# Start of a fused attention and feed-forward layer: the second block's rows transposed on TensorE, the value weight wv10 held for the first keys

## The chip, the cores and the metric

One Trainium2 chip, all eight NeuronCores of it. Each core works alone on four sequences of the batch of 32. The metric is the device time of the slowest core, in microseconds (us).

## The reference

One pre-layernorm transformer layer over x of 32 x 2048 x 1024 (float32), 16 heads of 64:

```
x = x + attn(layernorm(x))      # qkv = h @ attn_w.T + b; a key k meets the queries q >= k
                                # softmax over the keys of q.k / 8; out = probs @ v; out @ out_w.T + out_b
x = x + ffn(layernorm(x))       # s = h @ Win + bin        (64 features)
                                # g = sum over 16 of relu(s * W1 + b1) * W2 + b2
                                # out = g @ Wout + bout    (64 -> 1024)
```

## The kernel before

**Blocks and stages.** A core's 4 x 2048 tokens are cut into blocks of 512 tokens, four row tiles of 128 each. Stage i makes the projections of block i and the attention of a block whose keys are there. The name of a step carries its stage i and its tile or unit: LX loads a row tile of x, LS, LR and LN are the layernorm (statistics on VectorE, the root on ScalarE, the scaling on VectorE), then the normalised tile of 128 tokens x 1024 features is turned so that features lie on the partitions. V(i,t,r) is a value projection of tile t for eight heads r (8 matmuls with the weight wv), QK(i,u,0) and QK(i,u,1) are the queries and keys of the head pair u (8 matmuls each with wqk of that pair). IN(i,u,b) moves the queries and keys by DMA into s_qx and s_k; the scores S of a burst read both. E is the exponential on ScalarE, with a triangular mask on GpSimd where a tile meets the diagonal, A is probabilities x values, CT the DMA transpose of the attention's output.

**How a tile is turned.** In stage 0 each tile is turned on TensorE (step PT, line 1101): eight 128 x 128 transposes against the unit matrix s_unit into a PSUM bank, and one ScalarE copy (line 1313) out of it to s_ct[1]. From stage 1 on the tiles are turned by DMA (step T1, line 964, issued by SyncE from s_xln to s_xlnT). The matrix s_unit lies in the key staging buffer s_kst[1].

**The order.** A planner in Python, class Plan, plays the kernel through with costs written by hand and emits one list of steps; every engine walks this list in order and waits on semaphores. The planner's costs of a DMA only set the place of the steps, not their run time. TensorE's optional work stands in a list and is taken in that order as soon as its inputs are due. Where the planner finds TensorE idle, it puts a filler matmul (step H, line 1040).

**The weights.** GpSimd issues the weights (lines 1350 to 1367) in the order wv00 wv01 wqk0 wqk1 wqk2 wqk3 wv10 wv11 wqk4 wqk5 wqk6 wqk7 ow00 ow01 ow10 ow11 rows ffn; each is 128 partitions, stored as bfloat16. The first digit of wv and ow is the half of the heads or columns, the second the half of the rows. Both halves of one share a semaphore, so that one can only wait for both. Weight number a waits, from the fourth on, for

```
before = WEIGHTS[a - 2]
w.wait_ge(*landed(WEIGHTS[a - 3] if before in ("wv10", "ow00", "ow10") else before))
```

SyncE issues all other loads, the stores, IN, and every DMA transpose, in one order.

## Time and profile before

| | |
|---|---|
| median of 3 timed runs | 1782.77 us (1778.16 to 1819.32) |
| the profiled execution, its own time | 1770.3 us |
| its span on the slowest core (1 and 3) | 1768.7 us |
| its span on the other cores | 1755.2 to 1767.2 us |
| busy on the slowest core: TensorE, ScalarE, VectorE, GpSimd | 94%, 68%, 58%, 29% |

The span is from a core's first to its last instruction; 1.6 us of the profiled execution's time lie outside it. The profiled execution is faster than each of the three timed runs. Times inside the trace count from the start of the span.

### The profile page before, as it was taken

The numbers are of one execution on the slowest core, as the hardware profiler recorded it, in microseconds if no ns is written. First come the engines' busy times: TensorE is split into PE (matmuls) and PEld (weight loads), VectorE is DVE, ScalarE is ACT, GpSimd is POOL, SyncE is SP. The second block draws the span as 40 slices with busy tenths as digits, with TensorE's granted clock in tenths as the row PEclk, the third lists the DMA queues.
The fourth block names the chain that finished last, engine by engine and source line by source line (L and its number), as shares of the span: only waits on it lengthen the run. The fifth ranks groups of instructions, "written<-read, shape, count | busy, mean of one in ns | idle before, by whom it ended". The sixth has DMA issues, their size and how long they took to land.

```text
span 1768.7 us, 41456 instructions; the slowest of 8 cores (1755.2 to 1768.7 us)
## 1 busy us (share of the span) xinstructions
PE 1662.0 (94%) x15838; PEld 784.9 (44%) x15838; DVE 1017.5 (58%) x1991; ACT 1197.3 (68%) x1548; POOL 506.0 (29%) x666
## 2 busy tenths in 40 slices
PE   7789999999999999999999999999999999999787
PEld 3334444444444444444444444445444445455342
DVE  4355837455477755637457673744556746625476
ACT  1225778889735577888853577889944768899852
POOL 1334232311422432131232423131121232131270
PEclk9899999999999999999999999999999999999999
DMA  8985354442444744344343634443254444323343
GB/s 153 161 153 129 87 134 116 132 79 64 132 100 149 141 141 83 68 133 109 119 89 96 173 80 138 114 132 70 67 148 103 115 138 100 105 70 67 106 115 124
DMA packets 334628, 200.36 MB, mean 113 GB/s; under 512 B 289887, under 2 KB 306271, under 8 KB 334432
## 3 DMA queue, kind: packets, MB, share of 16 engines
q1 hardware_dynamic: 328688, 188.71, 41.9%
q0 software_dynamic: 4656, 8.92, 3.6%
q8 instruction: 127, 2.08, 0.5%
q14 instruction: 69, 0.57, 0.1%
q10 hardware_dynamic: 1088, 0.09, 0.0%
HBM read 87.13 MB, written 33.55 MB: 68 GB/s over the span
## 4 chain that ended last, share of the span: by engine, by line
PE 61%; DVE 11%; DMA 8%; SPq 7%; ACT 7%; issue 5%; POOL 1%; DVEq 0%; ACTq 0%; POOLq 0%
PE psF L1021 26%; PE psS L1065 12%; PE psO L1089 12%; PE psS L1021 10%; ACT s_probs L1310 4%; SPq L996 3%; DVE s_st L1220 3%; DVE s_xr L1256 3%; ACT s_ct L1332 2%; DVE s_xln L1243 2%; DMA s_xl<-x 2%; DMA s_xlnT<-s_xln 1%; SPq L983 1%; DMA s_ct<-s_xln 1%; DMA s_xr<-x 1%
## 5 line engine op out<-in xcount | busy, mean ns | idle before, releaser
L1310 ACT ACTIVATE s_probs<-psS 128x1024 bf16<-128x1024 f32 (+2 forms) x1256 | 1070.7, 913 | 421.2 <-PE psS L1065 389.0
L1388 POOL TENSOR_TENSOR s_probs<-s_probs,s_tril 128x256 bf16<-128x256 bf16 x512 | 347.1, 697 | 1126.1 <-ACT s_probs L1310 1124.3
L1089 PEld LDWEIGHTS psO<-s_v,s_probs 128*128 128x128 bf16 x8704 | 322.2, 98 | 179.9 <-issue 105.9
L1089 PE MATMUL psO<-s_v,s_probs 128*128 128x65 bf16 x8704 | 369.0, 194 | 15.8 <-DVE s_combn L1209 12.4
L1065 PE MATMUL psS<-s_q,s_k 64*128 64x512 bf16 (+3 forms) x1296 | 346.2, 349 | 18.5 <-ACT s_probs L1310 10.0
L1065 PE MATMUL psS<-s_qx,s_k 64*128 64x512 bf16 (+3 forms) x1296 | 345.9, 349 | 9.8 <-ACT s_probs L1310 6.5
L1021 PE MATMUL psF<-s_xlnT,s_wqk 128*128 128x512 bf16 x1280 | 319.7, 382 | 3.8 <-DVE s_kst L1175 2.2
L1021 PE MATMUL psF<-s_ow,s_ct 128*128 128x512 bf16 x712 | 179.7, 383 | 8.6 <-DVE s_xr L1256 7.0
L1021 PE MATMUL psF<-s_wv,s_xlnT 128*128 128x512 bf16 x656 | 164.6, 382 | 6.1 <-DMA s_xlnT<-s_xln 3.9
L1021 PEld LDWEIGHTS psF<-s_xlnT,s_wqk 128*128 128x128 bf16 x1280 | 110.8, 98 | 126.9 <-issue 17.8
L1065 PEld LDWEIGHTS psS<-s_q,s_k 64*128 64x128 bf16 x1296 | 93.9, 93 | 146.8 <-issue 68.4
L1021 PE MATMUL psS<-s_xlnT,s_wqk 128*128 128x512 bf16 x640 | 155.6, 380 | 2.5 <-ACT s_probs L1310 1.5
L1396 POOL TENSOR_TENSOR s_xr<-s_xr,s_ob 128x512 f32<-128x512 f32 x120 | 136.6, 1162 | 55.2 <-DMA s_xr<-x 55.2
L1065 PEld LDWEIGHTS psS<-s_qx,s_k 64*128 64x128 bf16 x1296 | 92.7, 93 | 125.0 <-issue 57.5
L1175 DVE TENSOR_SCALAR s_q<-psF,s_bqk 128x512 bf16<-128x512 f32 x81 | 60.6, 748 | 129.9 <-PE psF L1021 129.9
L1256 DVE TENSOR_TENSOR s_xr<-psF,s_xr 128x512 f32<-128x512 f32 x140 | 95.2, 680 | 58.6 <-PE psF L1021 40.2
L1184 DVE CAST s_v<-psF 128x512 bf16<-128x512 f32 x85 | 58.8, 691 | 109.6 <-PE psF L1021 109.4
L1209 DVE TENSOR_TENSOR s_combn<-psO,s_rc 128x256 bf16<-128x256 f32 (+1 forms) x272 | 111.2, 409 | 15.9 <-DMA s_ct<-s_combn 6.2
L1175 DVE TENSOR_SCALAR s_kst<-psF,s_bqk 128x512 bf16<-128x512 f32 x81 | 60.6, 748 | 97.6 <-PE psF L1021 97.5
L1332 ACT ACTIVATE s_ct<-s_xln,s_b,s_w 128x512 bf16<-128x512 f32 (+1 forms) x136 | 101.0, 804 | 10.1 <-DVE s_xln L1262 10.1
L1205 DVE RECIPROCAL s_rc<-psO 128x4 f32<-128x4 f32 (+1 forms) x272 | 47.3, 174 | 99.4 <-PE psO L1089 98.6
L1220 DVE BATCH_NORM_STATS2 s_st<-s_xl 128x6 f32<-128x512 f32 x132 | 83.9, 677 | 21.0 <-DMA s_xl<-x 20.9
(100 smaller groups left out, 1238.8 us busy)
## 6 DMA issues: line engine op xcount, KB each, us to landing
s_xl<-x SPq DMA_DIRECT2D x66, 512.0 KB, 4.5
s_xr<-x SPq DMA_DIRECT2D x62, 512.0 KB, 5.7
out<-s_xr SPq DMA_DIRECT2D x60, 512.0 KB, 3.2
s_qx<-s_q SPq DMA_DIRECT2D x256, 64.0 KB, 2.0
s_k<-s_kst SPq DMA_DIRECT2D x512, 32.0 KB, 1.9
s_wqk<-wqk_p POOLq DMA_DIRECT2D x8, 512.0 KB, 7.7
s_ct<-s_combn SPq DMA_TRANSPOSE x136, 2.3
s_wv<-wv_r POOLq DMA_DIRECT2D x4, 512.0 KB, 10.3
```

Source lines behind the costliest of these rows:

```text
L1021: mm = e.matmul(psF[f][0:rows, 0:mv.shape[-1]], lhs(c), mv, start=c == 0, stop=c == 7, skip_group_check=True)
L1065: mm = e.matmul(psS[:, o:o + nq], s_k[lo:lo + 64, ko:ko + 128], q[lo:lo + 64, u * QB + q0:u * QB + q0 + nq], start=True, stop=True, skip_g ...
L1089: mm = e.matmul(psO[:, k * 65:(k + 1) * 65], P[:, o:o + 128], s_v[:, (kt * NH + at.h) * 65:(kt * NH + at.h + 1) * 65], start=opening, stop ...
L1175: w.on(e.tensor_scalar(dst, psF[f], bias, None, ALU.add), *filled(key)).then_inc(free[f], 1)
L1184: w.on(e.tensor_copy(dst, src), *filled(key)).then_inc(free[f], 1)
L1209: w.on(e.tensor_tensor(dst, ov[:, :, 0:64], rc.broadcast_to([128, nt, 64]), ALU.mult), recipd, head + 1).then_inc(normed, 1)
L1220: e.bn_stats(s_st[a][:, b * 12 + h * 6:b * 12 + h * 6 + 6], src[:, h * 512:(h + 1) * 512]).then_inc(stat[a], 1)
L1256: w.on(e.tensor_tensor(xr, psF[bank[key]], xr, ALU.add), *filled(key)).then_inc(free[bank[key]], 1)
L1310: w.on(e.activation(s_probs[k % PB][:, c0:c1], psS[:, o + c0:o + c1], AF.Exp, bias=0.0, scale=0.125), scored, k + 1).then_inc(expd, 1)
L1332: e.activation(s_ct[made(i) % 2][:, a * QB + tk.start:a * QB + tk.stop], s_s[i][:, tk], AF.Relu, bias=s_b1[:, a:a + 1], scale=s_w1[:, a:a ...
L1388: made = w.on(e.tensor_tensor(dg, dg, tri, ALU.mult), expd, k + 1)
L1396: e.tensor_tensor(x, x, s_ob[:, c], ALU.add).then_inc(biased, 1)
```

## The change

It has four parts that reach the engines, and some costs of the planner.

- The four tiles of stage 1 are turned on TensorE too (PT(1,t)), copied by ScalarE to s_xlnT, and T1 begins with stage 2. The semaphore counts of the DMA transposes move down by one stage, and the layernorm tiles of stage 2 wait for the PTs of stage 1.
- s_unit moves from s_kst[1] to s_xln[1][1]. The second layernorm of stage 0 writes there, so it now waits for PT(1,3).
- The DMA of wv10 waits for the first pair's queries and keys (q_in[0] and k_in[0]).
- The wait of weight number a is written with AHEAD_BY = 2.
- In the planner a weight is taken to land later (3.4 + 4.0 us after its turn in place of 3.0 + 3.5), IN of stage 0 to take 4.5 us in place of 3.5, and 0.15 us are let go by ahead of the first scores. PT(1,t) stands first in the list of optional work behind the first phase.

```diff
+AHEAD_BY = 2
-                    self.fin[key] = self.weights_at + 3.5
+                    self.fin[key] = self.weights_at + 4.0
-            self.side("IN", "SP", ("IN", i, a, b), (key,), 2.6 if b else 1.2, 2.0 if i else 3.5)
+            self.side("IN", "SP", ("IN", i, a, b), (key,), 2.6 if b else 1.2, 2.0 if i else 4.5)
...
-            if i == 0:
+            if i <= 1:
                 continue
...
+                if i == 0:
+                    free += (("T1", 1, 3, 0),)
...
-            after = ((("LX", 0, 0, 0),), (("LX", 0, 1, 0),), (("LX", 0, 2, 0),))[k] if k < 3 else (("W", 0, k - 2, 0),)
+            after = ((("LX", 0, 0, 0),), (("LX", 0, 1, 0),), (("LX", 0, 2, 0),))[k] if k < 3 else (("W", 0, k - AHEAD_BY, 0),)
+            if name == "wv10":
+                after += (("in", ("QK", 0, 0, 1)),)
             self.side("W", "POOL", ("W", 0, k, 0), after, 2.0 if name == "rows" else 2.1 if name == "ffn" else 0.6,
-                      1.0 if name == "rows" else 3.0)
+                      1.0 if name == "rows" else 3.4)
...
+        for t in range(4):
+            self.chain("PT", 1, t, 0, (("LN", 1, 0, t),), mm=0.06)
         for u in range(1, 4):
             self.qk(0, u)
...
+            if n == 0:
+                self.now += 0.15
+                self.poll()
             self.add("S", bu.i, n)
...
-        s_unit = s_kst[1][:, 0:128]
+        s_unit = s_xln[1][1][:, 0:128]
...
-            if i:
-                w.wait_ge(xt_in[t % 2], 32 * (i - 1) + 16 * (t // 2 + 1))
+            if i >= 2:
+                w.wait_ge(xt_in[t % 2], 32 * (i - 2) + 16 * (t // 2 + 1))
             else:
-                out_of_psum(w, ("PT", 0, t, 0))
+                out_of_psum(w, ("PT", i, t, 0))
...
-                    w.wait_ge(xlnd[0], a + 1)
+                    w.wait_ge(xlnd[0], 4 * i + a + 1)
...
+                        if i == 0:
+                            psum_ready(w, ("PT", 1, 3, 0))
...
-                    elif i == 0 and b >= 2:
-                        psum_ready(w, ("PT", 0, b - 2, 0))
-                    elif i == 1 and b < 2:
-                        psum_ready(w, ("PT", 0, b + 2, 0))
+                    elif i <= 1 and b >= 2:
+                        psum_ready(w, ("PT", i, b - 2, 0))
+                    elif 1 <= i <= 2 and b < 2:
+                        psum_ready(w, ("PT", i - 1, b + 2, 0))
                     elif i:
-                        w.wait_ge(xt_in[b % 2], 32 * (i - 1) + 16 * (b // 2))
+                        w.wait_ge(xt_in[b % 2], 32 * (i - 2) + 16 * (b // 2))
...
-                    w.on(e.copy(token_cols(s_ct[1], a), psF[bank[s[:4]]].bitcast(BF16).rearrange(
+                    w.on(e.copy(token_cols(rows_buffer(i), a), psF[bank[s[:4]]].bitcast(BF16).rearrange(
...
-                        before = WEIGHTS[a - 2]
-                        w.wait_ge(*landed(WEIGHTS[a - 3] if before in ("wv10", "ow00", "ow10") else before))
+                        before = a - AHEAD_BY
+                        if WEIGHTS[before] in ("wv00", "wv10", "ow00", "ow10"):
+                            before -= 1
+                        if before > 0:
+                            w.wait_ge(*landed(WEIGHTS[before]))
+                    if WEIGHTS[a] == "wv10":
+                        w.wait_ge(q_in[0], 32)
+                        w.wait_ge(k_in[0], 64)
                     weights(WEIGHTS[a])
```

## Rows read from the trace of the kernel before

**Rows 1.** The page, busy time and share of the span, core 3.

```profile
PE 1662.0 (94%) x15838; PEld 784.9 (44%) x15838; DVE 1017.5 (58%) x1991; ACT 1197.3 (68%) x1548; POOL 506.0 (29%) x666
```

**Rows 2.** Span and mean granted TensorE clock of cores 3, 4 and 6.

```profile
core 3: 1768.7 us, clock 0.986
core 4: 1767.2 us, clock 0.984
...
core 6: 1755.2 us, clock 0.988
```

**Rows 3.** Busy time by stretch (header first): 20 to 140 us of cores 3, 4, 6.

```profile
core 3: us, PE busy (x) PEld busy (x) DVE busy (x) ACT busy (x) POOL busy (x), PEclk, DMA share, GB/s
20.00:140.00 120.00, 97.39 (x577) 42.41 (x578) 53.87 (x107) 26.97 (x38) 31.89 (x50) 0.91 0.84 148
...
20.00:140.00 120.00, 103.14 (x631) 45.19 (x632) 56.22 (x111) 29.42 (x42) 32.94 (x52) 0.90 0.86 149
...
20.00:140.00 120.00, 106.34 (x667) 47.44 (x678) 58.06 (x114) 32.24 (x45) 35.31 (x56) 0.94 0.83 163
```

**Rows 4.** TensorE's waits from 20 to 140 us, core 3: total, times, longest.

```profile
PE psS L1065 <- DMA s_k<-s_kst: 7.4, 1, 7.4
PE psS L1021 <- DMA s_wqk<-wqk_p: 4.2, 1, 4.2
PE psF L1021 <- DMA s_xlnT<-s_xln: 3.9, 1, 3.9
```

**Rows 5.** The same on core 4.

```profile
PE psS L1065 <- DMA s_k<-s_kst: 12.7, 2, 6.8
...
PE psF L1021 <- DMA s_xlnT<-s_xln: 1.5, 1, 1.5
```

**Rows 6.** The same on core 1.

```profile
PE psO L1089 <- DVE s_combn L1209: 7.3, 1, 7.3
```

**Rows 7.** Instructions in order of time, core 3: start, duration, [idle before <-releaser].

```profile
32.84 0.53 POOL L1353 DMA_DIRECT2D s_wv<-wv_r  x1 [3.85 <-DMA s_wqk<-wqk_p]
...
34.27 3.55 SPq L996 DMA_DIRECT2D s_k<-s_kst  x4
...
35.86 0.54 POOL L1350 DMA_DIRECT2D s_wqk<-wqk_p  x1
...
39.18 2.76 SPq L996 DMA_DIRECT2D s_k<-s_kst  x4
...
48.15 0.58 PE L1065 MATMUL psS<-s_q,s_k 64*128 64x512 bf16 x1 [7.41 <-DMA s_k<-s_kst]
...
49.33 2.74 PE L1021 MATMUL psF<-s_ct,s_wqk 128*128 128x512 bf16 x6
...
52.92 0.39 PE L1021 MATMUL psF<-s_wv,s_ct 128*128 128x512 bf16 x1 [0.60 <-DVE s_kst L1175]
...
57.02 0.47 PE L1089 MATMUL psO<-s_v,s_probs 128*128 128x65 bf16 x10
...
60.16 1.89 PE L1021 MATMUL psF<-s_wv,s_ct 128*128 128x512 bf16 x8
```

**Rows 8.** The chain that ended last, core 3: start, duration, what.

```profile
37.22 10.79 DMA s_k<-s_kst
```

**Rows 9.** The page's DMA issues, whole span: KB, median us to landing.

```profile
s_k<-s_kst SPq DMA_DIRECT2D x512, 32.0 KB, 1.9
```

**Rows 10.** DMA issues from 36 to 50 us, core 3.

```profile
s_wqk<-wqk_p POOLq DMA_DIRECT2D x1, 512.0 KB, 11.8
```

**Rows 11.** DMA from 65 to 80 us, core 3.

```profile
DMA packets 2501, 1.63 MB, mean 109 GB/s; under 512 B 2238, under 2 KB 2238, under 8 KB 2500
...
s_xlnT<-s_xln SPq DMA_TRANSPOSE x2, 10.4
```

**Rows 12.** Stage 0's transposes of one tile on TensorE, core 1.

```profile
12.76 0.61 PE L1101 MATMUL psS<-s_kst,s_xln 128*128 128x128 bf16 x8
```

**Rows 13.** VectorE's waits from 40 to 110 us, core 3: total, times, longest.

```profile
DVE s_st L1220 <- DMA s_xl<-x: 11.2, 2, 9.9
```

## The prediction

> **What bounds the kernel now.** The first view is the page's busy table: TensorE is busy 94% of the span and ScalarE 68% [rows 1], so the time is TensorE's work plus the moments in which it stands still. The second view is the busy time by stretch, because the change touches only the first two stages. From 20 to 140 us TensorE is busy for 97.4 us on core 3, 103.1 on core 4 and 106.3 on core 6 [rows 3]: it stands still for 22.6, 16.9 and 13.7 us. The third view is the list of spans: 1768.7, 1767.2 and 1755.2 us for the same cores [rows 2]. Span less standstill gives 1746.1, 1750.3 and 1741.5. So the cores differ mostly by what they lost at the start, and a microsecond of waiting taken out there should come out at the end nearly whole. There is no more to win than these 14 to 23 us, some 1% of the time; the reader should see that a measurement of this kernel, whose runs agree to about 2% of 1783 us, can hardly tell such a change from none.
>
> The fourth view says what TensorE waits for in that stretch. On core 3 it is the first keys, 7.4 us in one wait, a weight of queries and keys, 4.2 us, and the turned rows of stage 1, 3.9 us [rows 4]. Core 4 waits twice for keys, 12.7 us with 6.8 the longest, and 1.5 us for the turned rows [rows 5]. Core 1 has one more, 7.3 us, in which the probabilities' product waits for VectorE's s_combn [rows 6]; VectorE there waits for a CT transpose that SyncE issued late.
>
> **Part 1: wv10 held for the first keys.** In order of time on core 3 [rows 7]: GpSimd issues wv10 at 32.84 us, SyncE issues the first keys from 34.27 to 37.82, GpSimd wqk4 at 35.86, and the first scores start at 48.15 after 7.41 us of nothing, so that TensorE was free at 40.74. The keys are 4 x 32 KB and usually land in 1.9 us [rows 9]; here the last of them took 10.79 us [rows 8]. They share the DMA engines with three weights. With wv10 held, and wv11 and wqk4 behind it in GpSimd's order, only wqk3 is ahead of the keys, and it had landed by 35.86, since wqk4, issued then, stands behind a wait for it. Bounds of the landing are 1.9 and 10.8 us; I take 3, nearer to the free case since nothing large is left in flight. The keys are then there at 37.8 + 3 = 40.8, when TensorE is free: the gross gain is the 7.4 us (6 to 7 on the other cores).
>
> What is late next? The three weights now go out at about 41 us in place of 32.8 to 35.9. wqk4 took 11.8 us [rows 10] and so landed at 47.7; issued 5.1 us later it lands at 52.8. The value projections V(0,t,1) need wv10 and wv11, and TensorE came to them at 52.92 [rows 7]: no later than now. But until then it has little to do. Between 42 and 53 us stand the rest of QK(0,2,1), done before as well, the products of the first two heads at 0.47 us each [rows 7], and, if the second pair's keys are there, QK(0,3,1) at 1.7 us (8 matmuls span 1.89 with their overlap [rows 7]) and two more products. Those keys are issued from 39.18 to 41.94 [rows 7], that is, just as the three weights start. If they land as late as the first ones did, only 2 x 0.47 = 0.9 us is worked off ahead; if in 2 to 5 us, it is 0.9 + 1.7 + 0.9 = 3.6 us. I take 2.7, nearer to the upper end, because the issue of those keys begins 1.6 us before the weights'. The rest of the 7.4 us is spent in a later wait. To this comes the clock: the six matmuls behind the wait took 2.74 us [rows 7], 0.46 each against 0.22 in the run of eight, so the wait cost 1.4 us more than its length; planned fillers keep it up or don't (0 to 1.4, I take 0.8). **Part 1 gives 3.5 us, between 0.9 and 5.0.**
>
> On GpSimd, behind the held wv10 are wv11, wqk4 and the masks of the first probabilities. The masks need the same keys, so they lose nothing.
>
> **Part 2: four transposes from DMA to TensorE.** Added on TensorE: 4 tiles x 0.61 us [rows 12], 2.4 us, less overlap 2.0. Added on ScalarE: 4 copies of about a microsecond each; ScalarE is busy 27 to 32 of these 120 us [rows 3], hidden by that slack as long as no exponential stands right behind. Removed: four T1 on SyncE and the DMAs. Their direct price on TensorE is the wait for s_xlnT: 3.9 us on core 3, 1.5 on core 4 [rows 4, 5]. Their indirect price is the jam from 65 to 80 us: a mean of 109 GB/s, with two of these transposes taking 10.4 us to land in it [rows 11]; the 4.2 us wait for the weight on core 3 [rows 4] and the 7.3 us on core 1 [rows 6] lie there. It can be nothing (the weights and CT jam by themselves) up to all of both. I take all on cores 1 and 3, because no small transfer in these rows lands as slowly as those two transposes, and 2 of the 6 us of core 4's second wait for keys. Net: core 3 wins 3.9 + 4.2 - 2.0 = 6.1 us, core 4 wins 1.5 + 2.0 - 2.0 = 1.5 us. **The bounds are -2.0 + 1.5 = -0.5 and +10.**
>
> The DMA side can also be read by a rule. In the Trainium skill, Advanced Engine Details and Errata, X-Bar Transpose (TRN2), transpose DMAs are "as fast as regular DMAs". By that rule the four T1 are four ordinary small transfers and their removal frees next to nothing; the rows here show 10.4 us for them in the jam, but can't say who made the jam. That is the third rival below.
>
> **Part 3: two weights in flight.** Worked out, the new expression names the same predecessor as the old one for each weight: wv10, ow00 and ow10 already fell back by one, and wv00 is never two behind a waiting weight. So wqk4 still waits for wqk3 only, and goes out together with wv10 and wv11: three in flight as before. It costs and gives nothing at run time. Only the planner's costs move: scores of stage 0 are placed about 1 us later behind their keys, and work that needs weights later. This is inside the bounds above, plus 1 us either way for the rest of the plan, where steps may fall a little differently. s_unit's new place costs nothing: PT(1,3) stands ahead of the value projections of stage 1, and the layernorm that now waits for it comes behind the out projection of block 0, after them.
>
> **Sum.** Core 3: 3.5 + 6.1 = 9.6 us, to 1759. Core 4: 3.5 + 1.5 = 5.0 us, to 1762; it is now the slowest. So the slowest core goes from 1768.7 to about 1762, the profiled execution from 1770.3 to about 1763.5. It lies 12.5 us under the median of the timed runs, so on the median's scale the forecast is 1782.8 - 6.8 = 1776.
>
> **The rivals.** First, **the wait only moves**: the second pair's keys land 10.8 us after issue, part 1 is worth 0.9 us, and core 4 sets the end at 1767.2 - 2.4 = 1764.8: median 1779. For it speaks that the same three weights are released at the very moment when those keys are issued.
>
> Second, **TensorE meets late rows**, the case that ends slower. VectorE waited 11.2 us for rows of x, 9.9 of them for one tile [rows 13], and TensorE did not, since T1 was placed far behind. PT(1,t) stands first in the list and TensorE takes steps in order. If rows of stage 1 land as late as before while the plan counts on 5.5 us, the whole engine stands for up to 9.9 us. With 3.5 + 1.5 from above the balance is -4.9: 1775 profiled, median 1788. It decides when the rows come over 5 us later than planned. Against it: rows 2 and 3 of stage 1 are requested in the jam that part 2 should dissolve.
>
> Third, **the transposes weren't the jam**: part 2 gives 1.5 - 2.0 = -0.5 us and the other waits stay; core 3 then is at 1768.7 - 3.5 - 1.9 = 1763, core 4 at 1764: median 1778.
>
> Fourth, that **the change doesn't do what it says** holds for part 3 already; if it did hold back wqk4 until wv10 had landed, the pair 4 that it serves stands behind the four value projections (4 x 1.7 us) in the list, and the time would be the forecast's.
>
> **How the numbers follow.** Forecast 0.45, the wait only moves 0.2, the transposes weren't the jam 0.15, late rows 0.2. The range reaches from the upper bounds (5.0 + 10 less the 2 us by which another core takes over, and some spread of the runs: 1765) to the slow rival, 1788. None of the cases is 2% away (36 us), so within 2% gets 0.96, and each side 0.02 for a shifted plan or a disturbed measurement.
>
> **What would show it.** Part 1: the first scores at 41 to 42 us with no wait over 1.5 us for keys, wv10, wv11 and wqk4 issued right behind each other at about 41; if a wait for keys of several us stands at the second scores, the first rival holds. Part 2: no wait for s_xlnT before 140 us, PT(1,t) at 0.6 us a tile, more than 109 GB/s between 65 and 80 us, TensorE standing still for 12 to 15 us on core 3 from 20 to 140 us. A wait of TensorE at line 1101's transposes for s_xln is the second rival. A change of the span that doesn't match the standstill up to 140 us would prove the first step wrong: then it lies in the rest of the plan.

## The result and the profile after

The changed kernel takes 1789.2 us (median of 17 runs), the kernel before 1778.2 us in the same comparison. The ratio is 1.0055, with a 95% interval of 1.0037 to 1.0073: it is about 10 us slower. Forecast was 1776, in a range from 1765 to 1788. In some runs the cores of one die show a lower granted clock than the others, whatever the kernel; the ratios and the measure defined next leave such runs out.

A second measure is finer than the slowest core's time and is used below as **the loss**: the mean span over all eight cores and all compared runs of a kernel, less the same of the kernel before, run beside it. Its standard error is 0.5 to 1.6 us. For the changed kernel it is 1777.5 - 1765.3 = +12.2 us; there the spans of the kernel before are those run beside e1 to e4. In the other comparisons they average 1762.7 to 1764.4, so that losses of different comparisons can differ by 1 to 3 us for that reason alone.

The busy table of the page, after; it answers to [rows 1], but its core is 7:

```profile
PE 1682.3 (94%) x15889; PEld 795.1 (45%) x15889; DVE 1019.4 (57%) x1993; ACT 1198.0 (67%) x1550; POOL 506.2 (28%) x666
```

TensorE has 51 instructions more: the 32 transposes, and 19 fillers (matmuls whose result nobody reads, meant to keep the clock up). The list of spans and granted clocks, after; before they were 1768.7, 1767.2 and 1755.2 us for cores 3, 4 and 6 [rows 2]:

```profile
core 3: 1771.2 us, clock 0.985
core 4: 1783.7 us, clock 0.977
...
core 6: 1780.9 us, clock 0.978
core 7: 1786.0 us, clock 0.976
```

Core 3 lost 2.5 us, core 4 16.5 and core 6 25.7. Now the stretch from 20 to 140 us, in busy time by stretch (its header stands in [rows 3]), after, core 3 and then core 7:

```profile
20.00:140.00 120.00, 105.14 (x664) 48.34 (x663) 57.98 (x111) 30.51 (x42) 32.63 (x52) 0.94 0.79 140
```

```profile
20.00:140.00 120.00, 104.01 (x615) 47.78 (x616) 55.40 (x107) 29.34 (x40) 31.66 (x50) 0.87 0.77 137
```

On core 3 the standstill fell from 22.6 to 14.9 us, as forecast (12 to 15), and the span still grew. Over all eight cores the mean standstill in this stretch fell from 17.5 to 15.0 us, while the mean span of the same two profiles grew by 15.4 us. So standstill isn't what was lost. TensorE's waits in that stretch say what became of them (line, what was waited for, total, times, longest); after, core 3, against [rows 4]:

```profile
PE psS L1075 <- DMA s_k<-s_kst: 11.1, 4, 5.9
PE psF L1111 <- DVE s_xln L1255: 1.8, 1, 1.8
PE psS L1111 <- DVE s_xln L1255: 1.2, 1, 1.2
```

and core 7:

```profile
PE psS L1075 <- DMA s_k<-s_kst: 11.3, 4, 5.0
PE psF L1111 <- DVE s_xln L1255: 1.9, 2, 1.7
PE psF L1031 <- DMA s_wv<-wv_r: 1.7, 1, 1.7
```

On core 3 the single wait of 7.4 us for keys has become four waits with a sum of 11.1 us (over the eight cores the sum hardly moves, 10.0 before and 10.1 after). The waits for the turned rows and for the query and key weight are gone; in their place stand 3.0 us for the rows ahead of the transposes.

The instructions in order of time show where (after, core 7; start, duration, idle before, releaser; compare [rows 7]):

```profile
37.08 0.53 POOL L1365 DMA_DIRECT2D s_wv<-wv_r  x1 [8.57 <-DMA s_k<-s_kst]
...
39.64 0.39 PE L1075 MATMUL psS<-s_q,s_k 64*128 64x512 bf16 x1
...
44.91 0.37 PE L1075 MATMUL psS<-s_q,s_k 64*128 64x512 bf16 x1 [1.67 <-DMA s_k<-s_kst]
...
49.61 0.59 POOL L1365 DMA_DIRECT2D s_wv<-wv_r  x1
...
50.20 0.54 POOL L1362 DMA_DIRECT2D s_wqk<-wqk_p  x1
...
50.66 1.89 PE L1050 MATMUL psF<-s_ob 128*128 128x512 bf16 x8 [0.50 <-DVE s_kst L1185]
...
55.29 0.61 PE L1111 MATMUL psF<-s_xln 128*128 128x128 bf16 x8 [1.68 <-DVE s_xln L1255]
...
57.53 1.01 PE L1111 MATMUL psS<-s_xln 128*128 128x128 bf16 x8 [1.20 <-DVE s_xln L1255]
...
61.12 0.58 PE L1075 MATMUL psS<-s_q,s_k 64*128 64x512 bf16 x1 [1.72 <-DMA s_k<-s_kst]
...
62.85 1.90 PE L1031 MATMUL psF<-s_wv,s_ct 128*128 128x512 bf16 x4
...
87.59 0.58 PE L1075 MATMUL psS<-s_q,s_k 64*128 64x512 bf16 x1 [2.89 <-DMA s_k<-s_kst]
...
108.78 0.58 PE L1075 MATMUL psS<-s_q,s_k 64*128 64x512 bf16 x1 [5.02 <-DMA s_k<-s_kst]
```

The first scores start at 39.6 with no wait: that part works, even better than forecast. But wv11 and wqk4 don't go out behind wv10. They go out at 49.6 and 50.2 us, 12.5 us behind it and without any wait of their own, because in the order that the planner wrote for GpSimd six masked steps now stand between. Before, all three were next to each other, as the same view of the kernel before shows on core 7:

```profile
31.82 0.53 POOL L1353 DMA_DIRECT2D s_wv<-wv_r  x1 [2.59 <-DMA s_wqk<-wqk_p]
36.23 0.53 POOL L1353 DMA_DIRECT2D s_wv<-wv_r  x1 [3.88 <-DMA s_wqk<-wqk_p]
36.74 0.54 POOL L1350 DMA_DIRECT2D s_wqk<-wqk_p  x1
```

The value projections that need wv10 stand at 62.85 us; before they began at 52.92 on core 3 [rows 7], and on core 7 here:

```profile
52.55 0.61 PE L1021 MATMUL psF<-s_wv,s_ct 128*128 128x512 bf16 x1 [0.42 <-DVE s_kst L1175]
```

In the hole are eight fillers in a row (50.66).

**Where the time is lost** is seen from the start of ScalarE's k-th exponential, mean over the cores, after less before: -6.5 us at the first, -10.0 at the 10th (70 us), +2.0 at the 13th (85 us), +4.5 at the 31st (141 us), +4.2 at the 151st (290 us), +11.9 at the 1201st (1637 us). The 10 us by 70 us and the 12 behind them are mostly work put off, not time won and lost. Counted in the traces of core 7, TensorE has run 96 projection matmuls when the 10th exponential starts, and 152 before the change; when the 13th starts it is 176 against 184. The 56 put off are 12.3 us at 0.22 us each [rows 7], the 48 of them made up between the fourth and the fifth scores 10.6 us. The 31st exponential is nearly a fair place to compare: there the changed kernel has even 7 matmuls (1.5 us) more behind it, and is 4.5 us late. Another 7.7 us are lost behind 290 us, although the orders that the two plans write are the same from about 320 us of the plans' own clock on.

The page's row for the keys still reads 1.9 us to landing [rows 9]. Of the DMA from 65 to 80 us, core 3, after, against [rows 11]:

```profile
DMA packets 2029, 3.26 MB, mean 217 GB/s; under 512 B 1097, under 2 KB 1352, under 8 KB 2028
...
s_k<-s_kst SPq DMA_DIRECT2D x8, 32.0 KB, 7.3
```

The rate doubled there, as forecast, and the keys in it still take 7.3 us. But core 3 was the exception: in the same view of core 7 the mean is 206 GB/s before and 147 after, and over the eight cores it falls from 198 to 168.

### The profile page after: what moved, and what is told of

It is laid out like the page before. It is cut to its first block, busy times and chain, and to the rows that moved or that the text cites. A ratio compares the mean times of both kernels' runs of the same rounds, so it can differ in the third digit from the quotient of the medians.

```text
span 1786.0 us, 41557 instructions; the slowest of 8 cores (1770.2 to 1786.0 us)
## 1 busy us (share of the span) xinstructions
PE 1682.3 (94%) x15889; PEld 795.1 (45%) x15889; DVE 1019.4 (57%) x1993; ACT 1198.0 (67%) x1550; POOL 506.2 (28%) x666
## 4 chain that ended last, share of the span: by engine, by line
PE 61%; DVE 11%; DMA 8%; ACT 7%; SPq 6%; issue 5%; POOL 1%; DVEq 0%; ACTq 0%; POOLq 0%
PE psF L1031 25%; PE psO L1099 12%; PE psS L1075 12%; PE psS L1031 11%; ACT s_probs L1322 4%; SPq L1006 3%; DVE s_st L1230 3%; ACT s_ct L1344 2%; DVE s_xln L1255 2%; DVE s_xr L1268 2%; DMA s_k<-s_kst 2%; DMA s_ct<-s_xln 2%; DMA s_xl<-x 1%; DMA s_ct<-s_combn 1%; SPq L993 1%
## 5 line engine op out<-in xcount | busy, mean ns | idle before, releaser
L1099 PE MATMUL psO<-s_v,s_probs 128*128 128x65 bf16 x8704 | 372.3, 195 | 16.4 <-DVE s_combn L1219 12.2
L1031 PE MATMUL psF<-s_ow,s_ct 128*128 128x512 bf16 x704 | 180.1, 386 | 10.5 <-DVE s_xr L1268 8.5
L1031 PE MATMUL psS<-s_xlnT,s_wqk 128*128 128x512 bf16 x656 | 160.3, 381 | 2.1 <-ACT s_probs L1322 1.5
L1031 PE MATMUL psF<-s_wv,s_xlnT 128*128 128x512 bf16 x640 | 159.9, 380 | 2.4 <-DVE s_v L1194 1.0
L1031 PEld LDWEIGHTS psF<-s_ow,s_ct 128*128 128x128 bf16 x704 | 60.1, 99 | 80.3 <-issue 15.7
```

The lines of the kernel that those rows point to most:

```text
L1031: mm = e.matmul(psF[f][0:rows, 0:mv.shape[-1]], lhs(c), mv, start=c == 0, stop=c == 7, skip_group_check=True)
L1099: mm = e.matmul(psO[:, k * 65:(k + 1) * 65], P[:, o:o + 128], s_v[:, (kt * NH + at.h) * 65:(kt * NH + at.h + 1) * 65], start=opening, stop ...
```

## The experiments

Line numbers differ a little between kernels. For each stand the ratio with its interval and the loss as defined above; the table behind them has the waits.

**e1, the hold alone** (wait and plan; old costs, T1 of stage 1 by DMA).

```diff
+            if name == "wv10":
+                after += (("in", ("QK", 0, 0, 1)),)
...
+                    if WEIGHTS[a] == "wv10":
+                        w.wait_ge(q_in[0], 32)
+                        w.wait_ge(k_in[0], 64)
```

> The kernel before with only the hold of wv10 (the two waits, and the planner told of them); planner costs and transposes as before. Theory L (late weights): the hold moves wv11 and wqk4 behind six masks in GpSimd's order, so they go out some 12 us later than before; slower than before by 6 to 12 us, wv11 issued near 48 us, first scores near 40. Rival P (the transposes on TensorE are what costs): within 2 us of before. Rival C (the planner's new costs are what costs): within 2 us of before.

Measured: 1.004 [1.0014, 1.0066], loss +7.9 us. That is the size that theory L foresaw, but not its reason: TensorE's waits for weights haven't grown (2.5 us, 2.8 before, in the table), while those for the turned rows have, from 2.1 to 11.2 us.

**e2, the transposes alone** (all of the change but the hold and the planner's costs).

```diff
+        for t in range(4):
+            self.chain("PT", 1, t, 0, (("LN", 1, 0, t),), mm=0.06)
```

> The kernel before with only the four transposes of stage 1 on TensorE; no hold, planner costs as before. Theory L: faster by 1 to 6 us, since the waits for turned rows go and GpSimd's order of weights stays. Rival P: slower than before by 5 to 10 us. Rival C: within 2 us of before.

Measured: 1.0008 [0.9989, 1.0027], loss +2.6: theory L had it faster by 1 to 6 us, rival P slower by 5 to 10; it is nearest to rival C's 2 us either way. The wait for the turned rows is gone and another stands in its place. Instructions in order of time of this kernel, core 3:

```profile
77.55 3.24 SPq L1001 DMA_DIRECT2D s_k<-s_kst  x4
...
90.32 3.86 SPq L988 DMA_TRANSPOSE s_ct<-s_combn  x1
...
95.95 0.75 DVE L1180 TENSOR_SCALAR s_kst<-psS,s_bqk 128x512 bf16<-128x512 f32 x1 [5.05 <-DMA s_k<-s_kst]
...
96.76 3.60 PE L1026 MATMUL psS<-s_xlnT,s_wqk 128*128 128x512 bf16 x8 [9.87 <-DVE s_kst L1180]
96.78 2.56 SPq L1001 DMA_DIRECT2D s_k<-s_kst  x4
```

Of the DMA issues from 77 to 81 us, the same core:

```profile
s_k<-s_kst SPq DMA_DIRECT2D x4, 32.0 KB, 15.5
```

TensorE stands 9.87 us ahead of the same projections of stage 1, now for a bank of PSUM. VectorE couldn't empty it, since s_kst was still being read by four key transfers. SyncE had issued these from 77.55 to 80.79 us, ahead of the CT transpose at 90.32, and they took 15.5 us to land; the last one landed when VectorE's wait ended. So small transfers land as slowly here as in the jam of the kernel before, although no T1 of stage 1 is left. Over the eight cores TensorE's waits from 20 to 140 us sum to 19.9 us, and to 19.0 before.

**e3, the planner's costs alone.**

```diff
-                    self.fin[key] = self.weights_at + 3.5
+                    self.fin[key] = self.weights_at + 4.0
-            self.side("IN", "SP", ("IN", i, a, b), (key,), 2.6 if b else 1.2, 2.0 if i else 3.5)
+            self.side("IN", "SP", ("IN", i, a, b), (key,), 2.6 if b else 1.2, 2.0 if i else 4.5)
-                      1.0 if name == "rows" else 3.0)
+                      1.0 if name == "rows" else 3.4)
+            if n == 0:
+                self.now += 0.15
+                self.poll()
```

> The kernel before with only the planner's costs of the change (weights 3.4 + 4.0, the moves of stage 0 4.5, 0.15 ahead of the first scores). In GpSimd's order wqk4 then stands behind six masks, wv11 does not. Theory L: one of two weights late, slower by 1 to 6 us. Rival P: within 2 us. Rival C: slower by 6 to 10 us, as much as the whole change.

Measured: 0.9958 [0.9934, 0.9982], loss **-5.5**: faster than both kernels, the best of this study (1769.7 against 1776.3 us), which none of the three theories foresaw. The new costs do change what GpSimd does. Its DMA issues, core 7:

```profile
35.82 0.53 POOL L1356 DMA_DIRECT2D s_wv<-wv_r  x1 [3.54 <-DMA s_wqk<-wqk_p]
...
49.37 1.12 POOL L1353 DMA_DIRECT2D s_wqk<-wqk_p  x2
```

wqk4 falls behind the masks, to 49.4 us. Two weights in flight ahead of the first keys: it is the planner's order that brings this about, not the rewritten wait. How much of the 5.5 us this move is worth, e9 and e10 ask.

**e4, the changed kernel with wv11 and wqk4 put back right behind wv10** in GpSimd's order.

```diff
+        late = [s for s in self.steps if s.kind == "W" and WEIGHTS[s.a] in ('wv11', 'wqk4')]
+        rest = [s for s in self.steps if s not in late]
+        at = next(n for n, s in enumerate(rest) if s.kind == "W" and WEIGHTS[s.a] == 'wv10') + 1
+        self.steps = rest[:at] + late + rest[at:]
```

> The changed kernel with wv11 and wqk4 moved in GpSimd's order to right behind wv10, all else the same. Theory L: both go out at about 38 us, the value projections stop waiting, but TensorE's own order still has fillers up to them; it wins back 2 to 8 of the 10 us. Rivals P and C: within 2 us of the changed kernel, that is 8 to 12 us slower than before. By the prediction's first rival the second pair's keys would land late behind three weights, and the second scores wait several us.

Measured: 1.0062 [1.0033, 1.0091], loss +14.3, no help; theory L, which had 2 to 8 us won back, fails. With three weights released when the first keys land, the second keys wait behind them (TensorE's waits, core 0):

```profile
PE psS L1079 <- DMA s_k<-s_kst: 14.2, 3, 8.3
```

**e5, only the run-time wait**, the plan that of before.

```diff
+                    if WEIGHTS[a] == "wv10":
+                        w.wait_ge(q_in[0], 32)
+                        w.wait_ge(k_in[0], 64)
```

> The kernel before with only the two waits ahead of wv10 on GpSimd; the planner isn't told, so every engine's order is that of before and wv11 and wqk4 follow wv10 at once. This is what the prediction's part 1 was worked out for. Prediction: faster by 1 to 5 us, first scores at 41. Theory O (what costs is the order that the planner writes once it believes wv10 late): within 3 us of before, either side. Theory R (the late weights themselves cost): slower by 5 to 10 us, like the hold with its plan.

Measured: 1.002 [0.9987, 1.0052], loss +2.0. TensorE's waits, core 4, against [rows 5]:

```profile
PE psS L1065 <- DMA s_k<-s_kst: 11.6, 2, 9.0
PE psF L1021 <- DMA s_wv<-wv_r: 10.0, 2, 6.7
```

This is the prediction's first rival nearly as written, the wait only moves, and part of it moves to the value weight: over the eight cores the keys fall from 10.0 to 7.8 us and s_wv rises from 2.3 to 6.4. The expectations' theory O holds (within 3 us).

**e6, e7, e8, the three pairs** of costs, transposes and hold.

```diff
 e6, e7
-                    self.fin[key] = self.weights_at + 3.5
+                    self.fin[key] = self.weights_at + 4.0
...
 e6, e8
+            self.chain("PT", 1, t, 0, (("LN", 1, 0, t),), mm=0.06)
...
 e7, e8
+            if name == "wv10":
+                after += (("in", ("QK", 0, 0, 1)),)
...
+                        w.wait_ge(k_in[0], 64)
```

> The changed kernel without the hold (neither the waits nor the planner's knowledge of it). The means over the cores of the runs so far are before 1765, new costs only -5.5, transposes only +2.6, hold only +7.9, all three +12.2. If the parts add up: 2 to 4 us faster than before, and the whole change's excess over the sum, 7 us, lies with the hold. If the excess lies between the transposes and the costs: 3 to 6 us slower than before.

> The changed kernel without the transposes on TensorE. If the parts add up: 2 to 3 us slower than before. If the hold undoes what the costs win, since wv11 and wqk4 both stand behind the masks by either: 6 to 9 us slower, as with the hold alone.

> The changed kernel with the planner's old costs. If the parts add up: 10 to 11 us slower than before, as much as the whole change, which then owes nothing to the costs. If TensorE's transposes, first in the list, push the hold's late work further: 12 us or more.

Measured: e6 1.0001 [0.997, 1.0031], +0.4; e7 1.0027 [1.0, 1.0054], +5.0; e8 1.0064 [1.004, 1.0088], +12.4. Neither expectation of e6 and e7 holds: the parts don't add up. e8 is as its second expectation has it. With e1 to e3 and both kernels all eight combinations are timed. The hold adds 7.9 to none, 10.5 to costs, 9.8 to PT and 11.8 to both: **+10 on average**. The transposes add 2.6 to none, 4.5 to the hold, 5.9 to costs and 7.2 to both: **+5**. The costs add -5.5 to none, -2.9 to the hold, -2.2 to PT and -0.2 to both: **-2.7**. So the parts make each other worse. Alone they sum to 7.9 + 2.6 - 5.5 = +5.0 us, together they lose 12.2.

**e9, the kernel before with wqk4 behind the first masks; e10, e3 with wqk4 back behind wv11.**

```diff
 e9
+        masks = [n for n, s in enumerate(rest) if s.kind == "E" and self.bursts[s.a].slots[s.b].masks]
+        at = masks[2] + 1
 e10
+        at = next(n for n, s in enumerate(rest) if s.kind == "W" and WEIGHTS[s.a] == 'wv11') + 1
```

> The kernel before with one step moved: GpSimd issues wqk4 behind the masks of the first scores, as the planner with the new costs does; TensorE's order is that of before. Theory T (the new costs win because they leave two weights in flight ahead of the first keys in place of three): mean span 3 to 6 us below before, wait for the first keys 2 to 4 us shorter. Rival: the costs win by the order that they write on TensorE, and this kernel is within 1.5 us of before.

> The kernel with the new costs alone, and wqk4 put back right behind wv11, so that three are in flight. Theory T: the win of 5.5 us is gone to within 2 us of before. Rival (TensorE's order wins): still 4 to 6 us below before.

Measured: e9 0.9992 [0.9975, 1.0009], -2.8; e10 1.0011 [0.9985, 1.0037], -0.9. Both are nearer to theory T: the place of wqk4 is worth 2.8 us by e9 and 4.6 us by e10 against e3. What is left of e3's 5.5 us, if anything, lies in the orders of the other engines.

**e11, the changed kernel without 16 fillers** between the first scores and those of stage 1.

```diff
+        cut = next(n for n, s in enumerate(self.steps) if s.kind == "S" and s.i == 1)
+        self.steps = [s for n, s in enumerate(self.steps)
+                      if s.kind != "H" or n > cut or n < self.steps.index(next(t for t in self.steps if t.kind == "S"))]
```

> The changed kernel without its 16 filler matmuls between the first scores and the first scores of the second block. If the fillers delay real work: 2 to 5 us faster than the changed kernel. If they only fill time that waits would fill: same as the changed kernel within 1.5 us, or slower by 1 to 4 us as more stretches fall to half the clock.

Measured: 1.0034 [1.002, 1.0048], loss +4.9, 7.3 less than with them. Up to the 151st exponential it is as late as the changed kernel (+4.1 against +4.2): the fillers had filled waits (keys 10.1 us with them, 13.7 without, in the table). The 7.3 us come behind 290 us. Both expectations miss that, the one in size (2 to 5 us), the other in direction.

**e12, the hold in the planner alone**, with no wait in the kernel.

```diff
+            if name == "wv10":
+                after += (("in", ("QK", 0, 0, 1)),)
```

> The kernel before with the planner told of the hold but without the two waits on GpSimd: wv10 goes out at 32 us as before, wv11 and wqk4 behind six masks. The wait alone gave +2.0 us of mean span, wait and plan together +7.9. Theory O (the order costs): 5 to 8 us slower than before, though nothing waits for keys on GpSimd. Rival (the wait and the order cost only together): within 2 us of before.

Measured: 1.0063 [1.0041, 1.0085], loss +8.6, as much as e1. **The run-time wait isn't what costs; the order that the planner writes is.** TensorE's waits, core 7:

```profile
PE psS L1067 <- DMA s_k<-s_kst: 11.3, 3, 8.7
PE psS L1023 <- DMA s_xlnT<-s_xln: 11.0, 1, 11.0
```

and in order of time, the same core:

```profile
90.28 4.48 SPq L966 DMA_TRANSPOSE s_xlnT<-s_xln  x2
...
107.24 3.57 PE L1023 MATMUL psS<-s_xlnT,s_wqk 128*128 128x512 bf16 x8 [11.02 <-DMA s_xlnT<-s_xln]
```

The turned rows of stage 1 were waited for 1.7 us on this core before. The DMA issues from 88 to 96 us of the same core (KB each, median us to landing) say why it is 11 here:

```profile
s_ow<-ow_r POOLq DMA_DIRECT2D x2, 512.0 KB, 11.8
s_qx<-s_q SPq DMA_DIRECT2D x2, 64.0 KB, 6.1
s_k<-s_kst SPq DMA_DIRECT2D x2, 32.0 KB, 13.3
s_xlnT<-s_xln SPq DMA_TRANSPOSE x2, 12.9
```

The transposes, issued at 90.28 us together with two more weights, take 12.9 us to land, and so do keys (13.3). In the kernel before the same two transposes stand among fewer transfers (DMA issues from 84 to 102 us, core 7):

```profile
s_xlnT<-s_xln SPq DMA_TRANSPOSE x2, 5.0
```

On the other cores they take 4.0 to 5.4 us before and 6.1 to 15.8 us in e12.

**e13, the kernel before with 14 more fillers behind the one between first and fifth scores; e14, with the same 14 ahead of the first projections; e15, e12 without its 17 fillers.**

```diff
 e13, e14
+        self.steps = self.steps[:at] + [self.steps[at]] * 14 + self.steps[at:]
 e15
+        self.steps = [s for n, s in enumerate(self.steps) if s.kind != "H" or n > cut or n < first]
```

> The kernel before with 14 more fillers behind the one between the first and the fifth scores; nothing else moves. In the profile the changed kernel had 16 fillers there instead of 3, and without them it was 7.3 us quicker by mean span, a gain that arose only behind the 150th exponential. Theory A, fillers cost what they last (14 x 0.22 = 3.1 us): mean span 2 to 4 us over the kernel before, and the exponentials late by the same 3 us from about 60 us on to the end. Theory B, fillers at this place set off a later loss: mean span 6 to 10 us over, with the larger part arising behind 290 us. Theory C, fillers fill time in which TensorE would have stood anyway, and the loss lies in the order of the weights: mean span within 1.5 us of the kernel before.

> The kernel before with the same 14 fillers behind the last one ahead of the first projections, at about 17 us of the plan. Theory A: 0 to 3 us over the kernel before by mean span, less than with the fillers in the middle since TensorE waits for rows and weights there. Theory B, where any shift of TensorE's stream counts (its instructions lie elsewhere in the stream for all that follows), as in the middle: 6 to 10 us over. Theory C: within 1.5 us.

> The kernel before whose planner is told of the hold (no wait in the kernel), less the 17 fillers that this plan puts between the first scores and those of stage 1. With them it was 8.6 us over the kernel before by mean span. If the loss is the fillers', it is 0 to 3 us over; if it is the order of wv11, wqk4 and the value projections, 6 to 9 us over; if both share it, as in the changed kernel without its fillers (4.9 left of 12.2), 3 to 6 us over.

Measured: e13 1.0012 [0.9992, 1.0032], +2.3; e14 1.0025 [0.9999, 1.005], +0.5; e15 1.0095 [1.0073, 1.0117], +12.7. Fillers cost at most what they last (theory A) and little where TensorE waits anyway. Without them the held plan is worse by 4 us, not better, which no expectation of e15 had: they fill holes that the order makes (the 31st exponential is 9.6 us late with and without them), and the granted clock is higher with them. One less the granted clock, times the span, is 33.8 us in e15 against 26.1 before, and 28.9 in e12 against 27.3. No late loss is set off by fillers alone, so e11's late gain isn't explained by them.

**e16 to e18, whose order?** e16 is e12 with wv11 to wqk7 at the places among the masks that they have before; e17 is e12 with wv11 and wqk4 alone put back; e18 is the kernel before with wv11 and wqk4 behind the first three masked steps.

```diff
 e16
+        behind = {"wv11": 0, "wqk4": 0, "wqk5": 4, "wqk6": 6, "wqk7": 9, "ow00": 9}
 e17
+        late = [s for s in self.steps if s.kind == "W" and WEIGHTS[s.a] in ('wv11', 'wqk4')]
+        at = next(n for n, s in enumerate(rest) if s.kind == "W" and WEIGHTS[s.a] == 'wv10') + 1
+        self.steps = rest[:at] + late + rest[at:]
 e18
+        at = masks[2] + 1
+        self.steps = rest[:at] + late + rest[at:]
```

> The kernel whose planner is told of the hold (no wait in it), but GpSimd takes wv11, wqk4, wqk5, wqk6 and wqk7 at the places among the masks that they had before; TensorE's, ScalarE's and VectorE's orders are those of the held plan. The held plan alone was 8.6 us over the kernel before by mean span. If GpSimd's late place of the weights makes the loss, 0 to 3 us over. If the order that the planner gave TensorE makes it (value projections and the next heads' keys put off because the weights are believed late), 7 to 12 us over, with the fifth scores as late as in the held plan.

> As the run before it, but only wv11 and wqk4 go back to their old place, behind wv10; wqk5 to wqk7 stay behind the masks. If wv11 and wqk4 matter, as that run; if the later weights do, 7 to 10 us over; if TensorE's order does, both are 7 to 12 us over.

> The kernel before, in which GpSimd takes wv11 and wqk4 behind its first three masked steps, wqk5 right behind them; TensorE's order is that of before, with the value projections where they were. If GpSimd's place makes the loss, 5 to 12 us over the kernel before, in waits of TensorE for s_wv. If TensorE's order makes it, -3 to +3 us: first keys a few us earlier, a wait for s_wv of the same size.

Measured: e16 1.0092 [1.0067, 1.0118], **+17.3**; e17 1.006 [1.0038, 1.0082], +9.7; e18 1.0032 [1.0003, 1.0061], +5.6. With GpSimd's order as before and the other engines' as under the hold, the loss doesn't fall but doubles. TensorE's waits of e16, core 7:

```profile
PE psS L1036 <- DMA s_xlnT<-s_xln: 16.3, 1, 16.3
PE psS L1080 <- DMA s_k<-s_kst: 11.6, 3, 4.9
```

Core 7 is an extreme here: over the eight cores the wait for the turned rows is 8.2 us, less than e12's 9.3, the waits sum to 29.4 us (25.3 in e12), and no single one explains the doubling. The other way round, in e18, it is the value weight on the same core:

```profile
PE psF L1026 <- DMA s_wv<-wv_r: 13.0, 2, 9.6
PE psS L1070 <- DMA s_k<-s_kst: 12.0, 2, 11.5
```

At the 31st exponential (141 us) e12 is 9.6 us late, e16 17.8, e17 10.7 and e18 2.3. So in this stretch the order on the engines other than GpSimd carries the greater part of the hold's loss, wherever the weights stand. Late weights by themselves have a share too: e18 loses 5.6 us, in waits for s_wv, as its expectation for GpSimd's place said (5 to 12 us), though its weights stand behind three masked steps and e12's behind six.

**The ledger of 20 to 140 us,** from one profiled execution of each kernel. Waits of TensorE, us, each the mean over the eight cores of the totals in the view of its waits; the fillers there; and how late the 31st exponential (141 us) is.

| kernel | keys | turned rows, or rows for PT | weights | all | fillers | 31st exp. | loss |
|---|---|---|---|---|---|---|---|
| before | 10.0 | 2.1 | 2.8 | 19.0 | 3 | 0 | 0 |
| after | 10.1 | 3.0 | 0.9 | 15.0 | 18 | +4.5 | +12.2 |
| e1 hold | 9.5 | 11.2 | 2.5 | 26.9 | 17 | +12.0 | +7.9 |
| e2 PT | 5.6 | 0.4 | 2.0 | 19.9 | 1 | +1.7 | +2.6 |
| e3 costs | 5.9 | 6.0 | 2.0 | 16.0 | 13 | -0.3 | -5.5 |
| e7 costs, hold | 12.0 | 0.1 | 1.0 | 16.9 | 27 | +4.9 | +5.0 |
| e8 hold, PT | 7.4 | 0.4 | 2.6 | 18.2 | 15 | +5.4 | +12.4 |
| e11 | 13.7 | 4.1 | 0.9 | 19.8 | 2 | +5.8 | +4.9 |
| e12 | 9.8 | 9.3 | 3.2 | 25.3 | 17 | +9.6 | +8.6 |
| e13 | 11.0 | 2.0 | 2.3 | 19.4 | 17 | +3.4 | +2.3 |

Three terms give the column of the 31st exponential to within 2.5 us: the change of all waits, 0.22 us for each filler more, and about 2.7 us for the transposes where they are. For the changed kernel they make -4.0 + 15 x 0.22 + 2.7 = +2.0 against +4.5; for e1 +7.9 + 3.1 = +11.0 against +12.0; for e12 +9.4 against +9.6; for e13 +3.5 against +3.4. So TensorE's waits did fall by 4 us, and 6 us of work that wasn't there before took their place. Of the 2.5 us left in the changed kernel, 1.5 are the 7 projection matmuls that it has done ahead by then. The terms aren't complete: in e6 and e16, which the table leaves out, they miss by 3.0 and 4.3 us.

## Why the prediction was wrong

The measured 1789.2 us lie 1.2 us above the top of the range, and the change makes the kernel slower where it was to be faster. The second rival's 1788 is close to them by luck: its reason, late rows of x, isn't the one found. That nothing here reaches 2% was right.

**Reading the standstill** ("span less standstill", the first step). Its own test failed: on core 3 the standstill fell by 7.7 us while the span grew by 2.5. The three cores had supported it weakly from the start: their spans lie 13.5 us apart, and 8.8 us are left when the standstill is taken off (1750.3 less 1741.5 us). After the change cores 3 and 7 still lie 13.7 us apart by that measure. Busy time counts fillers and half-clock matmuls as work. The measure would have needed the fillers and the transposes taken out of it first.

**Part 1, the first keys.** Right in its first half: the first scores start at 39.6 us on core 7 with no wait. **This step failed: "the three weights now go out at about 41 us".** Only wv10 does (37.1); wv11 and wqk4 go out at 49.6 and 50.2. I had carried over the order [rows 7] and moved only the wait, although the diff also adds the dependence to the planner. The whole plan changes with it: the held plan puts the value projections and other steps off, and TensorE then meets slow transfers at other places. The price of the bare wait was forecast at -3.5 us (bounds -5.0 to -0.9) and is +2.0 by e5 (error 1.6), so the first rival describes it better. The price of telling the planner was forecast at nothing and is +8.6 by e12.

**Part 2, the transposes.** 0.61 us a tile was right for the tiles at full clock, one took 1.01 us; the end of the wait for s_xlnT was right too. The rate from 65 to 80 us rose on core 3 (217 GB/s) and fell on average. Forecast for the transposes was 6.1 us gained on core 3 and 1.5 on core 4; by the four pairs they cost 5 us. Two terms were mis-sized: the waits of PT itself for s_xln, set to nothing in the forecast and 3.0 us here, and the gain on the other waits. **This step failed: "I take all on cores 1 and 3, because no small transfer in these rows lands as slowly as those two transposes".** The view that it was read from, the DMA issues of the kernel before from 65 to 80 us on core 3, has two that land more slowly than the 10.4 us of T1:

```profile
s_qx<-s_q SPq DMA_DIRECT2D x2, 64.0 KB, 15.4
s_k<-s_kst SPq DMA_DIRECT2D x4, 32.0 KB, 12.2
```

And e2 shows the jam's wait come back under another name, 9.87 us behind keys that took 15.5 us to land, with the sum of all waits where it was. The third rival's reasoning, that T1 didn't make the jam, is closer, though it had them cost 0.5 us, a tenth of what they do. By the rule that it drew on (the Trainium skill, Advanced Engine Details and Errata, X-Bar Transpose (TRN2)) transposes go as fast as ordinary transfers; the trace of the kernel before agrees in this stretch, 10.4 us for T1 beside 12.2 us for ordinary transfers of 32 KB. The second rival, late rows, does occur at line 1111, but at 1.7 and 1.2 us, not at 5 to 9.9, and isn't what made the kernel slower.

**Part 3, two in flight.** Right that the rewritten wait changes nothing. Wrong that "it costs and gives nothing at run time" beyond 1 us: e3 is 5.5 us faster by the costs alone, about half or more of it (e9, e10) since they move wqk4 behind the masks. Nor does the change touch only the first two stages: with the new costs the order that the plan writes for TensorE differs up to about 300 us of the plan's clock, in stage 2. "Plus 1 us either way for the rest of the plan" was the bound that should have been wide. It was set from the planned delays (1 us) and not from what lies beyond a changed order: a list scheduler answers 0.5 us with other orders on five engines. In the eight combinations and e9 to e18 such orders are worth -5.5 to +17.3 us.

**The sum.** Forecast -6.8; by averages over the combinations +10 + 5 - 2.7 = +12.3, measured +12.2. The two agree nearly by construction, since each average holds the measured combinations; the parts taken alone give +5.0, and the other 7 us lie in how they act together.

**What stays open.** Behind 290 us the changed kernel loses another 7.7 us, and almost nothing in the orders differs there. That is one profile against one, and single executions of one kernel scatter by 2 to 3 us (standard deviation) in their mean span. Part is the clock: one less the granted clock, times the span, averages 33.2 us in its compared runs against 28.1 before, so 5.1 us of the 12.2 lie there; e11 has 29.9 against 27.3, and e3, the fast one, 23.0 against 28.1, which is nearly all of its gain. Why the clock falls more often, far from the change, isn't settled: e13 and e14 rule out the fillers alone, e1 and e12, with the hold, have no such late loss (12.0 and 9.6 us at the 31st exponential, 7.9 and 8.6 in the timed loss), e2 with the transposes has little (1.7 and 2.6), e8 with both has it (5.4 and 12.4), and e11, with both and all costs but without the fillers, hasn't (5.8 and 4.9). Which of the moved steps on TensorE carries the held plan's loss (value projections, or the second half of the heads' projections) wasn't separated either.

## What to carry to other kernels

When a diff changes a planner's input, print the order that comes out for every queue before pricing a single wait: the order cost +8.6 us, the wait +2.0. An early gain that is paid back at once, as at the 10th and 13th exponential here, is first to be checked for work put off. Before a standstill is called time, take fillers and added instructions out of the busy time. And releasing several large loads at the moment when a small urgent transfer becomes due only moves the wait to the next such transfer; a weight that falls behind other work of its queue (wqk4 in e9, -2.8 us) spreads them.

## What the runs showed of the hardware

- The issue of one DMA transpose of s_combn took SyncE 1.20 us (before, core 7, at 79.11) to 4.82 us (the same core, at 68.26), and 3.86 us in e2 (core 3); four 32 KB key transfers together took 2.56 us (e2, core 3, at 96.78) to 4.62 us (before, core 7, at 60.12).
- A key transfer's time to landing is longer where large transfers are in flight: 1.9 us in the median over the span, 7.3 us from 65 to 80 us after, 10.8 us beside three weights [rows 8], 13.3 beside two weights and two transposes (e12), 15.5 in e2 (core 3, from 77 us).
- Eight 128x128 transposes on TensorE took 0.61 us at 55.29 and 1.01 us at 57.53 (after, core 7). The clock fell in between, behind two waits of TensorE, 1.68 and 1.20 us, among short products; busy time by stretch, core 7, after:

```profile
57.00:60.00 3.00, 1.87 (x10) 0.99 (x10) 0.91 (x3) 2.02 (x3) 0.84 (x2) 0.50 1.03 208
57.00:65.00 8.00, 5.74 (x41) 3.09 (x42) 1.51 (x5) 3.75 (x5) 2.64 (x5) 0.50 0.78 218
```

The granted clock is 0.50, the 1.2 GHz level, for these eight microseconds, although there were 12 fillers from 49 to 59 us to keep it up. A transpose moved to TensorE into a stretch like this costs two thirds more than the row of a quiet stretch says (1.01 against 0.61 us).
